# Operand transfers whose outermost dimension is 16 and 64 instead of 8 and 2, and a subtraction moved from VectorE to GpSimd

## The chip, the cores and the metric

The kernel runs on one core of a Trainium2 chip, in one launch. The metric is the device time in microseconds (us) of that launch; of several runs the median counts.

## What is computed

Sixteen images x of 64 channels and 128 x 128 pixels in float32 go through two layers, each with a group norm in front and a residual behind:

```python
x = x + L0(gn(x))        # pad, 4x4 convolution 64 -> 64, its weight made from small gate matrices
x = x + L1(gn(x), ...)

# L1:
x = conv1x1(x, w_in)                     # 64 -> 192 channels
xf = rfft2(x as 16x16 patches) * fft_w   # a filter for each channel and frequency
x = irfft2(xf)
x1, x3, x5 = x*w1, depthwise 3x3, depthwise 5x5
g = gelu(x1)
out = conv1x1(concat(g*x3, g*x5, x1), w_out)   # 576 -> 64 channels
```

Nearly all of the change lies in L1. Values are carried as a high float16 half and a low one (value minus high half); a product is three matmuls over these halves (`SPLITS`).

## The kernel before, in words

`stage0` builds weights, `stage1` does the first layer for all 16 images, `stage2` the second. In `stage2` each engine runs a program of its own, in the order written, and the engines meet only at semaphores. SyncE (SP) issues every DMA.

**Body.** After a prologue come 16 bodies, one for an image n (`bodies`). A body does three things beside each other: the **depthwise part** of image n, the **front** of image n+1 (a little of n's own at the start), and the **projection** of image n-1. Body 0 has no projection, body 15 has a front only in its first quarter, and after body 15 stands a **tail**, the projection of image 15 by itself. A body has 16 **halves** H (`halves`, by w, tr, h), a half has nine units v = 0..8. Three units make a step S.

**Depthwise part.** SP loads a tile `ct` of spatial data from the DRAM tensor Y (`tiles`, L738). For a unit, TensorE makes eight matmuls into `dw` (L1164) and every second unit an aligned copy into `mid` (L1149); ScalarE takes gelu of `mid` into `g` (L923), VectorE multiplies `g` by `dw` (L1038, `product`). After three units ScalarE writes the high half of `g` to `gs` (L929, `gates_high`), GpSimd the low half (L853, `gates_low`), and SP stores `gs` to the DRAM tensor Gd (L744). VectorE also builds the matmul weights `cw` (L987).

**Front.** The two PSUM banks `front` are one resource, handled in slots; a half has two slots, s0 at v = 0 and 3 and s1 at v = 5 and 8. In halves with F >= 1 (12 of 16) a slot is a chain: TensorE expands into `front` (L1123, v = 0 or 5); VectorE weighs it by the filter into `f32` (L1016, `weigh`); ScalarE writes the high half `fx[:, 0]` (L906, `filtered`, counts `ahi`); **VectorE writes the low half `fx[:, 1]` (L1023, `weighed_low`, counts `ready`)**; TensorE, which waits for `ready`, makes the inverse transform (L1133, v = 3 or 8); ScalarE copies the even part (L911); VectorE unfolds (L1029, L1030); only then may TensorE expand the next slot. ScalarE and GpSimd write the halves of the unfolded result to `y` (L917, and L848, `unfold_low`). SP stores `y` to Y (L729). With F = 0 (four halves) the chain is another one, and VectorE keeps both low halves there (L1005, L1009). GpSimd also writes low halves of the normed input (L842) in four halves, two of which have F = 3.

**Projection.** 48 steps for an image (`STEP_AT`: three in each half but the first, after v = 0, 5 and 8). A step t needs two operands from DRAM: `gt` from Gd (L757) and `yt` from Y (L759), each 128 partitions wide, in three buffers by k = t % 3. TensorE makes four matmuls with `yt` (L1179) and six with `gt` (L1183); both wait on the semaphore `d_in[k]`. SP issues the operands of step t+3 once `d_used[k]` tells that step t is done. After three steps VectorE adds `pd` to `res` (L1044). Which (row, channel) of Gd and Y lands on which partition is set by the access pattern on the DRAM side, and the weights `wg` and `w3` are laid out by the host in the same order.

Residuals and results move in transfers of 512 KB (`res` L766, `out` L773, `xin` L722).

Of the kernel before, what the change touches and what calls it, by code (L numbers as in the profile page):

```python
# [22 lines left out]
ALU = mybir.AluOpType  # L23
ACT = mybir.ActivationFunctionType

P = 128
C = 64
HW = 128
RP = HW // 2
HID = 192  # L30
# [549 lines left out]
def stage2(nc, a, N):  # L580

    ctx = ExitStack()
    with ctx:
# [130 lines left out]
        def _(sp):  # L714
# [32 lines left out]
            def operands(n, t):  # L747
                it, k = t // KC, t % KC
                if t == 0:
                    for b in range(3):  # L750
                        sp.wait_ge(g_out[b], (n + 1) * (32 * NG // 3))
                if t % 12 == 0:
                    residual_in(n, t // 12)
                sp.wait_ge(d_used[k], n * 16 + it + OPEN)
                sp.sem_inc(issued, 1)
                at = position(it)
                sp.dma_start(gt[k][:], dram(a["Gd"], (n % RING) * GDN + k * P * 32 * GW + at * 32 * GW,  # L757
                                            [[512 * GW, 8], [2 * GW, 16], [1, 2 * GW]])).then_inc(d_in[k], 16)
                sp.dma_start(yt[k][:], dram(a["Y1"], (n % RING) * Y1N + at * 2 * HID * Y1W + k * C * Y1W + 1 + TP,  # L759
                                            [[HID * Y1W, 2], [Y1W, C], [1, 32 * TP]])).then_inc(d_in[k], 16)  # L760
# [73 lines left out]
        def _(pool):  # L834
# [15 lines left out]

            def gates_low(n, S):
# [3 lines left out]
            def body(n, proj, after):  # L855
                for w, tr, h, has_front in halves(after):
# [3 lines left out]
                    for sub in range(3):  # L860
                        if first is not None and sub == 2:
                            norm(n + 1, first)
                        if has_front and F and sub:
                            unfold_low(fn, F, 4 * tr + 2 * h + sub - 1)
                        gates_low(n, 3 * H + sub)
                    if first is not None:
                        norm(n + 1, first + 1)
# [3 lines left out]
            for F in range(1, 3):  # L871
                for s in range(8):
                    unfold_low(0, F, s)
# [106 lines left out]
        def _(dve):  # L980
# [40 lines left out]
            def weighed_low(n, F, s):  # L1021
                dve.wait_ge(ahi, operand_no(n, F, s))
                nc.vector.tensor_tensor(fx[:, 1], f32[:], fx[:, 0], ALU.subtract).then_inc(ready, 1)  # L1023

# [21 lines left out]
            def body(n, proj, after):  # L1046
                for w, tr, h, has_front in halves(after):
# [3 lines left out]
                    for v in range(9):  # L1051
# [13 lines left out]
                        if has_front and F and v in (0, 5):  # L1065
                            weighed_low(fn, F, s)
# [13 lines left out]
            for F in range(1, 3):  # L1080
                for s in range(8):
                    weigh(0, F, s)
                    weighed_low(0, F, s)
# [207 lines left out]
def _layouts(x, L0_conv_gates, L1_conv_w_in, L1_conv_fft_w, L1_conv_w1, L1_conv_w3, L1_conv_w5, L1_conv_w_out):  # L1291
# [37 lines left out]
    d["w1c"] = w1.reshape(KC, C)[:, p % C].T  # L1329
# [5 lines left out]
    d["w3"] = np.concatenate([wx, wx])  # L1335
    d["wg"] = wg.transpose(2, 0, 3, 1, 4).reshape(P, KC, C)
# [22 lines left out]
```

## Time and profile before

| what | us |
|---|---|
| median of three runs | 13595.78 (13591.34 to 13631.33) |
| the profiled execution, time | 13601.37 |
| its span, first to last instruction | 13599.3 |
| TensorE busy | 8996.4 (66%) |
| VectorE, ScalarE, GpSimd busy | 5359.2, 3763.5, 3599.5 |
| granted TensorE clock, mean | 0.818 |
| DMA moved | 1915.94 MB, mean 141 GB/s |

The stretches of the span that are spoken of below: everything ahead of body 0 (0 to 2731 us, the first layer in most of it), body 0 (2731 to 3122), fourteen bodies of about 670 us each (3122 to 12519), body 15 (12519 to 13128) and the tail (13128 to the end). They are read from the 144 VectorE products L1038 of each body. Busy times are unions of an engine's instructions in a stretch; the idle time in front of an instruction is given with the engine or transfer that released it. In a table of windows, the DMA share is the mean busy share of the core's 16 DMA engines.

### The profile page before, as it was taken

What the parts mean: (1) busy time and instruction counts of PE and PEld (TensorE: products, weight loads), DVE (VectorE), ACT (ScalarE), POOL (GpSimd) and SP (SyncE); (2) the same over time, 40 slices, a digit from 0 to 9 for tenths busy, and PEclk for the clock granted to TensorE, in tenths of its full rate; (3) what the DMA queues carried; (4) which work ended last, traced back from release to release, by engine and by line L of the source; (5) the groups of instructions that cost most, each with busy time, mean ns of one, the idle gap of its engine ahead of it and who ended that gap; (6) DMA issues with size and microseconds to landing.
All of it is one profiled execution on the core that took longest, in us unless ns stands there. A gap on an engine that the chain in (4) does not pass through costs nothing.

```text
span 13599.3 us, 191789 instructions
## 1 busy us (share of the span) xinstructions
PE 8996.4 (66%) x68304; PEld 4847.9 (36%) x68304; DVE 5359.2 (39%) x7025; ACT 3763.5 (28%) x5412; POOL 3599.5 (26%) x2637
## 2 busy tenths in 40 slices
PE   3999999386656666666666666666666666666542
PEld 1444444353333333333333333333333333333210
DVE  2222222275444444444444444444444444444310
ACT  0111100253333333233333333333333333333210
POOL 1211211153232223222322322222322223222210
PEclk6999999698888787878887888787878888888765
DMA  8555553255555555555555555555556555556543
GB/s 74 90 96 94 91 99 62 49 147 158 156 161 157 158 161 161 154 160 159 159 158 160 160 158 161 157 159 157 161 157 162 156 159 156 162 157 162 156 130 102
DMA packets 1491694, 1915.94 MB, mean 141 GB/s; under 512 B 88513, under 2 KB 1138241, under 8 KB 1482497
## 3 DMA queue, kind: packets, MB, share of 16 engines
q1 hardware_dynamic: 1490816, 1904.55, 55.6%
q8 instruction: 514, 8.42, 0.3%
q14 instruction: 364, 2.97, 0.1%
HBM read 1130.35 MB, written 774.05 MB: 140 GB/s over the span
## 4 chain that ended last, share of the span: by engine, by line
issue 50%; POOL 17%; SPq 9%; DMA 2%; PE 2%; DVE 2%; ACT 1%; POOLq 0%; DVEq 0%; ACTq 0%
POOL gs L853 10%; POOL y L848 5%; POOL xn L842 2%; SPq L744 2%; DMA yt<-Y 2%; SPq L757 2%; SPq L738 2%; SPq L759 1%; SPq L766 1%; SPq L773 1%; PE dw L1164 1%; SPq L729 1%; PE front L1123 0%; DVE cw L987 0%; PE front L1133 0%
## 5 line engine op out<-in xcount | busy, mean ns | idle before, releaser
L1164 PE MATMUL dw<-ct,cw 128*128 128x363 f16 x18432 | 3600.8, 348 | 0.0
L853 POOL TENSOR_TENSOR gs<-g,gs 128x1090 f16<-128x1090 f32 x768 | 1778.6, 2316 | 5304.8 <-ACT gs L929 5304.8
L1179 PE MATMUL pd<-yt,c_W 128*64 128x512 f16 x3072 | 648.2, 511 | 3090.0 <-DMA yt<-Y 3090.0
L1164 PEld LDWEIGHTS dw<-ct,cw 128*128 128x128 f16 x18432 | 1803.7, 105 | 1672.9 <-issue 766.4
L1038 DVE TENSOR_TENSOR g<-dw,g 128x363 f32<-128x363 f32 x2304 | 1210.6, 531 | 2875.9 <-PE dw L1164 2366.2
L554 PE MATMUL psC<-xn,c_Wc 128*128 (+1 forms) x9216 | 2042.0, 384 | 133.3 <-DVE img L493 89.6
L923 ACT ACTIVATE g<-mid,c_w1g 128x363 f32<-128x363 f32 x2304 | 1171.8, 558 | 3155.6 <-PE mid L1149 3109.4
L848 POOL TENSOR_TENSOR y<-unfolded,y 128x512 f16<-128x512 f32 x768 | 1025.2, 1358 | 2208.6 <-ACT y L917 2208.6
L929 ACT ACTIVATE gs<-g 128x1090 f16<-128x1090 f32 x768 | 853.0, 1111 | 1857.4 <-DVE g L1038 1033.5
L554 PEld LDWEIGHTS psC<-xn,c_Wc 128*128 128x128 f16 x9216 | 902.4, 98 | 1261.4 <-issue 133.5
L1179 PEld LDWEIGHTS pd<-yt,c_W 128*64 128x64 f16 x3072 | 125.1, 123 | 3395.8 <-DMA yt<-Y 3071.1
L987 DVE TENSOR_TENSOR cw<-c_tabs,c_cmask 128x1024 f16<-128x1024 f16 x768 | 1266.9, 1650 | 0.0
L1149 PE MATMUL mid<-ct,c_sel 32*32 32x363 f16 x9216 | 648.3, 361 | 582.8 <-ACT g L923 582.5
L1183 PE MATMUL pd<-gt,c_Wg 128*64 128x512 f16 x4608 | 890.7, 507 | 0.0
L493 DVE TENSOR_TENSOR img<-psC,img 128x512 f32<-128x512 f32 x256 | 176.8, 691 | 1579.4 <-PE psC L554 1302.6
L1123 PE MATMUL front<-c_Win,xn 128*128 128x128 f16 x9216 | 665.5, 236 | 189.4 <-DVE unfolded L1030 153.3
L1016 DVE TENSOR_TENSOR f<-front,c_wf 128x512 f32<-128x512 f32 x768 | 492.6, 682 | 692.1 <-PE front L1123 691.6
L1023 DVE TENSOR_TENSOR fx<-f,fx 128x1024 f16<-128x1024 f32 x384 | 675.0, 1758 | 219.5 <-ACT fx L906 215.0
L1044 DVE TENSOR_TENSOR res<-pd,res 128x512 f32<-128x512 f32 x256 | 279.0, 1090 | 1205.4 <-PE pd L1183 1173.1
L1123 PEld LDWEIGHTS front<-c_Win,xn 128*128 128x128 f16 x9216 | 608.4, 107 | 319.9 <-DVE unfolded L1030 193.6
L1133 PE MATMUL front<-c_Bi,fx 128*128 128x128 f16 x9216 | 613.1, 226 | 128.7 <-DVE fx L1023 128.7
L401 POOL TENSOR_TENSOR xn<-raw,xn 128x2064 f16<-128x2064 f32 x64 | 254.7, 3980 | 1650.2 <-ACT xn L434 1646.4
(98 smaller groups left out, 5839.4 us busy)
## 6 DMA issues: line engine op xcount, KB each, us to landing
Gd<-gs SPq DMA_DIRECT2D x768, 545.0 KB, 14.0
gt<-Gd SPq DMA_DIRECT2D x768, 545.0 KB
ct<-Y SPq DMA_DIRECT2D x384, 562.0 KB, 18.5
Y<-y SPq DMA_DIRECT2D x192, 1056.0 KB, 16.4
yt<-Y SPq DMA_DIRECT2D x768, 264.0 KB
img<-in_x SPq DMA_DIRECT2D x32, 2048.0 KB, 24.4
raw<-in_x SPq DMA_DIRECT2D x64, 1024.0 KB, 18.1
xs<-img SPq DMA_DIRECT2D x32, 2048.0 KB, 18.9
```

What stands on the lines that cost most here:

```text
L554: last = nc.tensor.matmul(psC[:, p, :], a["Wc"][:, wi, si * 4 + kw, :], view(xn[b][:], di * (RP + 2) * FR_W + (c * 4 + si) * FR_W + kw, [[ ...
L848: last = nc.gpsimd.tensor_tensor(placed(s, 1, e), unfolded(e), placed(s, 0, e), ALU.subtract)
L853: nc.gpsimd.tensor_tensor(gs[S % 3][:, 1], g[S % 2][:], gs[S % 3][:, 0], ALU.subtract).then_inc(glo, 1)
L923: nc.scalar.activation(g[S % 2][:, b * NB:b * NB + NB], mid[:, (S * SUB + b) % 2, 0:NB], ACT.Gelu, scale=a["w1g"][:, S:S + 1]).then_inc(gl, 1)
L929: nc.scalar.activation(gs[S % 3][:, 0], g[S % 2][:], ACT.Copy).then_inc(ghi, 1)
L987: nc.vector.tensor_tensor(view(cw[S % 3][:], 0, [[128, 8], [4, 32], [1, 4]]), view(a["tabs"][:], S * 256, [[32, 8], [1, 32], [0, 4]]), vie ...
L1023: nc.vector.tensor_tensor(fx[:, 1], f32[:], fx[:, 0], ALU.subtract).then_inc(ready, 1)
L1038: nc.vector.tensor_tensor(g[S % 2][:, at], dw[:, b, 0:NB], g[S % 2][:, at], ALU.mult).then_inc(gate, 1)
L1123: last = nc.tensor.matmul(front[:, r, pw * 128:(pw + 1) * 128], view(xn[:], patch(di, s) + (pw * 2 + r) * 128, [[1, 128]]), a["Win"][:, wi ...
L1164: last = nc.tensor.matmul(dw[:, b, 0:NB], cw[S % 3][:, wi, q, :], view(ct[G % 3][:], s * Y1W + b * NB + (q // 2) * TP + q % 2, [[1, NB]]), ...
L1179: nc.tensor.matmul(pd[C * h:C * h + C, :], a["W3"][:, wi, k, :], view(yt[k][:], 16 * h * TP, [[TP, 16], [1, 32]]), start=(k == 0 and wi == ...
L1183: last = nc.tensor.matmul(pd[C * h:C * h + C, :], a["Wg"][:, wi, k, :], view(gt[k][:], di * GW + 16 * h * TP + at, [[TP, 16], [1, 32]]), s ...
```

## The change

Two edits, and what follows from the first in the host's layouts.

1. In `operands` (L757 to L760) the first two dimensions of the DRAM side are exchanged: `gt` is read as [16][8][2 rows of GW] and not [8][16][...], `yt` as [64][2][...] and not [2][64][...]. The destinations, the bytes, the length of each contiguous run and the issues' number and order stay. The data lands on other partitions, so the host lays `w1c`, `w3` and `wg` out in the new order.
2. `weighed_low` goes from VectorE's program to GpSimd's, with the same operands and semaphores. In a half with F >= 1 GpSimd's order was: gates 3H; unfold s0; gates 3H+1; [norm]; unfold s1; gates 3H+2; [norm]. It is now: low half of s0; gates 3H; gates 3H+1; [norm]; low half of s1; unfold s0; gates 3H+2; unfold s1; [norm]. On VectorE the instruction is taken out behind the product of v = 0 and of v = 5. In the prologue it stands ahead of the unfolding of the same slot.

```diff
--- before.py
+++ after.py
@@ -755,9 +755,9 @@
                 sp.sem_inc(issued, 1)
                 at = position(it)
                 sp.dma_start(gt[k][:], dram(a["Gd"], (n % RING) * GDN + k * P * 32 * GW + at * 32 * GW,
-                                            [[512 * GW, 8], [2 * GW, 16], [1, 2 * GW]])).then_inc(d_in[k], 16)
+                                            [[2 * GW, 16], [512 * GW, 8], [1, 2 * GW]])).then_inc(d_in[k], 16)
                 sp.dma_start(yt[k][:], dram(a["Y1"], (n % RING) * Y1N + at * 2 * HID * Y1W + k * C * Y1W + 1 + TP,
-                                            [[HID * Y1W, 2], [Y1W, C], [1, 32 * TP]])).then_inc(d_in[k], 16)
+                                            [[Y1W, C], [HID * Y1W, 2], [1, 32 * TP]])).then_inc(d_in[k], 16)
 
             def residual_in(n, i):
                 sp.wait_ge(r_out, (n * 4 + i - 1) * 32 + OPEN * 64)
@@ -848,6 +848,10 @@
                     last = nc.gpsimd.tensor_tensor(placed(s, 1, e), unfolded(e), placed(s, 0, e), ALU.subtract)
                 last.then_inc(ylo, 1)
 
+            def weighed_low(n, F, s):
+                pool.wait_ge(ahi, slot_no(n, F, s) + 1)
+                nc.gpsimd.tensor_tensor(fx[:, 1], f32[:], fx[:, 0], ALU.subtract).then_inc(ready, 1)
+
             def gates_low(n, S):
                 pool.wait_ge(ghi, n * 2 * NG + S + 1)
                 nc.gpsimd.tensor_tensor(gs[S % 3][:, 1], g[S % 2][:], gs[S % 3][:, 0], ALU.subtract).then_inc(glo, 1)
@@ -860,9 +864,13 @@
                     for sub in range(3):
                         if first is not None and sub == 2:
                             norm(n + 1, first)
-                        if has_front and F and sub:
-                            unfold_low(fn, F, 4 * tr + 2 * h + sub - 1)
+                        if has_front and F and sub != 1:
+                            weighed_low(fn, F, 4 * tr + 2 * h + sub // 2)
+                        if has_front and F and sub == 2:
+                            unfold_low(fn, F, 4 * tr + 2 * h)
                         gates_low(n, 3 * H + sub)
+                    if has_front and F:
+                        unfold_low(fn, F, 4 * tr + 2 * h + 1)
                     if first is not None:
                         norm(n + 1, first + 1)
 
@@ -870,6 +878,7 @@
                 norm(0, s)
             for F in range(1, 3):
                 for s in range(8):
+                    weighed_low(0, F, s)
                     unfold_low(0, F, s)
             bodies(pool, body)
 
@@ -1018,10 +1027,6 @@
                                                    view(a["wf"][:], mh * HID + (F - 1) * C, [[0, 8], [1, C]]), ALU.mult)
                 last.then_inc(fm, 1)
 
-            def weighed_low(n, F, s):
-                dve.wait_ge(ahi, operand_no(n, F, s))
-                nc.vector.tensor_tensor(fx[:, 1], f32[:], fx[:, 0], ALU.subtract).then_inc(ready, 1)
-
             def unfold(n, F, s):
                 dve.wait_ge(bhi, operand_no(n, F, s))
                 until(dve, ylo, filt_no(n, F, s))
@@ -1062,8 +1067,6 @@
                             else:
                                 spectrum_low(fn, s)
                         product(n, S, v % 3)
-                        if has_front and F and v in (0, 5):
-                            weighed_low(fn, F, s)
                         if v % 3 == 1 and (S + 2 < 2 * NG or after):
                             bands((S + 2) % (2 * NG), n * 2 * NG + S + 2)
                         t = STEP_AT.get((H, v))
@@ -1080,7 +1083,6 @@
             for F in range(1, 3):
                 for s in range(8):
                     weigh(0, F, s)
-                    weighed_low(0, F, s)
                     unfold(0, F, s)
             for S in range(2):
                 bands(S, S)
@@ -1326,14 +1328,14 @@
     tab = tab.reshape(NG, 4, 2, 16, 4, 32).transpose(3, 1, 0, 2, 4, 5).reshape(16, 1, 4, 2 * NG, 128)
     d["tab"] = np.broadcast_to(tab, (16, 2, 4, 2 * NG, 128)).reshape(P, 2 * NG, 128)
     w1 = np.asarray(L1_conv_w1).reshape(HID)
-    d["w1c"] = w1.reshape(KC, C)[:, p % C].T
+    d["w1c"] = w1.reshape(KC, C)[:, p // 2].T
     d["d_w1g"] = w1.reshape(NG, 4, 2)[:, p % 4].transpose(1, 0, 2).reshape(P, 2 * NG)
     d["win"] = np.asarray(L1_conv_w_in).reshape(HID, C)[:, perm].T.reshape(-1)
     d["wout"] = np.asarray(L1_conv_w_out).reshape(C, 3 * HID)[perm].T.reshape(-1)
     wg = d["wout"][:2 * HID * C].reshape(2, KC, 8, 8, C)
     wx = d.pop("wout")[2 * HID * C:].reshape(KC, C, C).transpose(1, 0, 2)
-    d["w3"] = np.concatenate([wx, wx])
-    d["wg"] = wg.transpose(2, 0, 3, 1, 4).reshape(P, KC, C)
+    d["w3"] = np.repeat(wx, 2, 0)
+    d["wg"] = wg.transpose(0, 3, 2, 1, 4).reshape(P, KC, C)
     phi, pos, neg = _basis()
     fw = np.asarray(L1_conv_fft_w).reshape(HID, 144)
     d["fw"] = np.stack([fw[:, pos], fw[:, neg]]).reshape(2, HID, 2, P).transpose(3, 2, 0, 1)
```

How the second edit stands in the instruction order. First GpSimd in a half with F = 2 of body 0, before (`gs` is `gates_low`, `y` is `unfold_low`):

```order
L853 TENSOR_TENSOR gs<-g,gs 128x1090 [waits gates_hi] x2
L848 TENSOR_TENSOR y<-unfolded,y 128x16x2x16 [waits y_hi] x2
L853 TENSOR_TENSOR gs<-g,gs 128x1090 [waits gates_hi]
L848 TENSOR_TENSOR y<-unfolded,y 128x16x2x16 [waits y_hi] x2
L853 TENSOR_TENSOR gs<-g,gs 128x1090 [waits gates_hi] x2
```

The half begins with the second instruction of the first row and ends with the first of the last. The same half after the change (L853 is now `weighed_low`, L857 `gates_low`):

```order
L853 TENSOR_TENSOR fx<-f,fx 128x1024 [waits operand_hi]
L857 TENSOR_TENSOR gs<-g,gs 128x1090 [waits gates_hi] x2
L853 TENSOR_TENSOR fx<-f,fx 128x1024 [waits operand_hi]
L848 TENSOR_TENSOR y<-unfolded,y 128x16x2x16 [waits y_hi] x2
L857 TENSOR_TENSOR gs<-g,gs 128x1090 [waits gates_hi]
L848 TENSOR_TENSOR y<-unfolded,y 128x16x2x16 [waits y_hi] x2
```

The low half of s1 stands behind the gates of step 3H+1, and each unfolding behind one more instruction than before. SP's order is the same row for row.

## Rows read from the trace of the kernel before

**Rows 1.** Waits of the whole span: waiting engine and line, releaser: us, times, longest.
```profile
PE pd L1179 <- DMA yt<-Y: 3090.0, 539, 29.5
```

**Rows 2.** Windows: body 0, 3, 15, tail. Length, busy per engine (instructions), PEclk, DMA share, GB/s.
```profile
2731.00:3122.00 391.00, 321.44 (x3181) 205.70 (x3180) 287.78 (x343) 218.13 (x328) 199.73 (x112) 0.94 0.55 147
4466.00:5132.00 666.00, 425.10 (x3685) 239.57 (x3682) 294.78 (x361) 218.07 (x328) 197.73 (x113) 0.81 0.58 160
12519.00:13128.00 609.00, 361.14 (x2439) 169.20 (x2437) 185.87 (x233) 139.65 (x213) 125.72 (x62) 0.77 0.54 153
13128.00:13599.00 471.00, 112.51 (x480) 35.97 (x480) 16.86 (x16) 0.00 (x0) 0.00 (x0) 0.50 0.37 103
```

**Rows 3.** Timeline, a projection step and an issue in a middle body: start, us, what.
```profile
8032.97 1.07 PE L1179 MATMUL pd<-yt,c_W 128*64 128x512 f16 x4 [10.56 <-DMA yt<-Y]
...
8038.36 12.47 SPq L738 DMA_DIRECT2D ct<-Y  x1
```

**Rows 4.** DMA issues in body 3: number, KB each, median us from issue to landing.
```profile
Gd<-gs SPq DMA_DIRECT2D x48, 545.0 KB, 14.2
gt<-Gd SPq DMA_DIRECT2D x48, 545.0 KB
Y<-y SPq DMA_DIRECT2D x13, 1056.0 KB, 16.8
ct<-Y SPq DMA_DIRECT2D x24, 562.0 KB, 18.8
yt<-Y SPq DMA_DIRECT2D x48, 264.0 KB
res<-xs SPq DMA_DIRECT2D x8, 512.0 KB, 14.0
xin<-xs SPq DMA_DIRECT2D x8, 512.0 KB, 15.1
out_dram<-res SPq DMA_DIRECT2D x8, 512.0 KB, 10.4
```

**Rows 5.** The same view of body 0.
```profile
Gd<-gs SPq DMA_DIRECT2D x48, 545.0 KB, 2.9
```

**Rows 6.** Windows of the products L1038 alone, the two groups of eight halves of body 0.
```profile
2731.00:2933.00 202.00, 37.61 (x73) 0.92 0.57 154
2933.00:3122.00 189.00, 36.87 (x72) 0.96 0.52 140
```

**Rows 7.** Timeline of body 0, slot s1 of a half with F = 2.
```profile
3076.74 1.06 ACT L906 ACTIVATE fx<-f 128x1024 f16<-128x1024 f32 x1 [3.02 <-DVE f L1016]
...
3077.83 1.23 DVE L1023 TENSOR_TENSOR fx<-f,fx 128x1024 f16<-128x1024 f32 x1 [0.68 <-ACT fx L906]
3078.59 1.11 ACT L929 ACTIVATE gs<-g 128x1090 f16<-128x1090 f32 x1
...
3079.11 1.51 PE L1133 MATMUL front<-c_Bi,fx 128*128 128x128 f16 x24 [0.79 <-DVE fx L1023]
3079.78 2.25 POOL L853 TENSOR_TENSOR gs<-g,gs 128x1090 f16<-128x1090 f32 x1 [3.24 <-ACT gs L929]
3079.86 3.25 DVE L987 TENSOR_TENSOR cw<-c_tabs,c_cmask 128x1024 f16<-128x1024 f16 x1
...
3086.53 2.25 POOL L848 TENSOR_TENSOR y<-unfolded,y 128x512 f16<-128x512 f32 x2 [4.49 <-ACT y L917]
```

**Rows 8.** Timeline, a projection step that found its operands landed.
```profile
8014.98 0.66 PE L1179 MATMUL pd<-yt,c_W 128*64 128x512 f16 x4
...
8015.48 0.83 PE L1183 MATMUL pd<-gt,c_Wg 128*64 128x512 f16 x6
```

**Rows 9.** Timeline of the prologue, a slot with nothing beside it.
```profile
2614.80 1.23 DVE L1023 TENSOR_TENSOR fx<-f,fx 128x1024 f16<-128x1024 f32 x1 [1.12 <-ACT fx L906]
```

**Rows 10.** Groups by line, whole span: busy us, mean ns.
```profile
L987 DVE TENSOR_TENSOR cw<-c_tabs,c_cmask 128x1024 f16<-128x1024 f16 x768 | 1266.9, 1650 | 0.0
L1023 DVE TENSOR_TENSOR fx<-f,fx 128x1024 f16<-128x1024 f32 x384 | 675.0, 1758 | 219.5 <-ACT fx L906 215.0
```

## The prediction

> **What bounds the kernel now.** I read the waits first. TensorE stood idle for 3090 us in front of the first projection matmul, each time until the `yt` transfer had landed [rows 1]: 23% of the span and the longest idle time of TensorE. The timeline shows such a stop, 10.56 us ahead of step work of about 2 us, and beside it SP held for 12.47 us in the issue of one `ct` load [rows 3]: the transfers ahead of it had not drained. Then the stretches [rows 2]. Body 0 does the same depthwise work and front as the others, but has no projection, and takes 391 us; body 3 takes 666 us. The projection's own matmuls cannot make up 275 us: a step whose operands had landed takes 0.50 + 0.83 = 1.33 us [rows 8], 48 of them 64 us. And a 545 KB store of `gs` lands in 2.9 us in body 0 [rows 5] but in 14.2 us in body 3 [rows 4], though the mean DMA share hardly differs, 0.55 and 0.58. In the tail nothing but operands and residuals moves, TensorE works 112.5 of 471 us, and still the share is only 0.37 [rows 2]. So something narrower than the 16 engines is full.
>
> I test one idea of what it is: a transfer is cut along its outermost dimension, 8 pieces for `gt` and 2 for `yt`. The busiest engines then carry, for an image, from the KB of [rows 4]: `gs` 48 x 545/16 = 1635; `ct` 24 x 562/16 = 843; `y` 12 x 1056/16 = 792 (12 belong to an image, one more fell into the window); the 24 transfers of 512 KB 768; `gt` 48 x 545/8 = 3270; `yt` 48 x 264/2 = 6336. Together 13644 KB in 666 us, 20.5 KB/us. In the tail they carry 3270 + 6336 + 16 x 512/16 = 10118 KB in 471 us, 21.5 KB/us. Two stretches with quite different traffic give one rate for one engine, so I take it that these engines are full all through bodies 1 to 15 and the tail. The Trainium skill, "DMA: Bandwidth & Descriptors", section "Why a DMA increments its semaphore by 16 and not by 1", states it as a rule: a copy uses the largest number of engines up to 16 that divides the slowest dimension of both sides. That would be 8, 2, and after the change 16 and 16. The two rates above agree with it.
>
> **The change, part by part.**
>
> *Transfers.* With 16 pieces each, an engine carries 6465 KB for an image, at 20.5 KB/us 315 us. The DMA share gives another floor, since it counts what the packets took: 0.58 x 666 = 386 us spread over all 16. I take 386 for the floor of a body; the operands and residuals are 386 - 0.55 x 391 = 171 us of it, and in the tail 0.37 x 471 = 174, the same work. 386 us is below body 0's 391, so the transfers leave the path that sets a body's end.
>
> *What is late next.* Body 0 shows the kernel without that wait: eight halves with F = 1 and 2 take 189 us, 23.6 each, the first eight 202 [rows 6]. There a slot's chain goes round TensorE, VectorE and ScalarE, and TensorE waits a little at its ends, 0.79 us in [rows 7].
>
> *Low half on GpSimd, F >= 1, 12 halves.* The instruction takes 1.23 us alone on VectorE [rows 9] and 1.76 us on average [rows 10]. GpSimd did 1090 columns of the same types in 2.25 us [rows 7], so 1024 take 2.11. In the prologue 16 slots stand in one chain with GpSimd free: 16 x (2.11 - 1.23) = 14 us. In a body the order costs more than the instruction. Slot s1 in [rows 7]: the high half is ready at 3077.80; VectorE had the low half at 3079.06 and the inverse began at 3079.11. Now GpSimd must first do the gates of the step, which wait for ScalarE's 3078.59 to 3079.70 and take to 3082.03; the low half ends at 3084.15: 5.1 us later. Slot s0 of the next half has the gates and the two unfolding instructions (2.25 us, [rows 7]) ahead of it; when I shift the same rows, it comes some 2.7 us later. Against this VectorE is freed of 2 x 1.76 us, and its `cw` that took 3.25 us beside GpSimd's work held the unfolding back by about 2; it takes 1.65 on average [rows 10]. I give back 3 us and take **+5 us a half**, with 0 (hidden or repaid) and +8 (nothing repaid) as ends. Two halves have the norm of GpSimd in front as well; that is within the ends.
>
> *Projection in a half.* Three steps of 1.33 us. Two of them stand between an expansion and its inverse, where TensorE now idles for GpSimd, so they cost nothing while that idle time is there; if it goes, they cost 2.7 us in its place. One is to pay, 1.4 us. In the four halves with F = 0 all three are, 4 us. VectorE's L1044 (16 in a body) lies beside.
>
> *The host's layouts* cost nothing on the device: the same shapes are loaded.
>
> **Sum**, against the profiled span:
> - ahead of body 0: 2731 + 14 = 2745
> - body 0: 391 + 12 x 5 = 451
> - bodies 1 to 14: 391 + 12 x (5 + 1.4) + 4 x 4 = 484, and 6 for transfers that land later than in body 0, since the share is 386/490 = 0.79 on average and Y's stores come in bursts: 490 each, 6860
> - body 15: four halves with front at 202/8 + 6.4 = 32, 127; twelve without: the transfers' floor, 0.54 x 609/16 = 20.6 us each, 247; together 374
> - tail: floor 174; TensorE's own 112.5 lies under it; 30 more for the first operands, the residuals' issue and the last store: 204.
>
> 2745 + 451 + 6860 + 374 + 204 = 10634 us. The profiled execution took 13601.37 us, 5.6 above the median of the three runs, and its span 13599.3, 3.5 above; so I predict **10630 us** for the median, 22% less.
>
> **Rivals.**
> 1. *The strided reads are slower.* Successive rows of `gt` on one engine now lie 512 GW elements, 1.1 MB, apart, where they were neighbours. For: nothing in the trace; the stores of Y also jump from row to row. Against: `yt` rows jumped already within its pieces. If operands and residuals take twice their 171 us, a body's floor is 215 + 342 = 557 and the tail's 348: 2745 + 451 + 14 x 557 + 500 + 350 = 11844 us. The Trainium skill, same page, section "Latency and other measured facts", bears on it: a row pitch of 4 MiB halved the rate of copies, one of 512 KiB did not. The trace shows no such pitch for `gt`.
> 2. *The same, and it decides: slower.* With operands and residuals at 666 - 215 = 451 us, 2.6 times their 171, the transfers bound a body as before. At three times a body takes 215 + 513 = 728 and the tail 513: 2745 + 451 + 14 x 728 + 671 + 513 = 14572 us.
> 3. *GpSimd's order costs more than +8.* The gates of 3H+1 wait for a product, which waits for a matmul, which waits for the slot; the stops could add up, with the norm in two halves. At a body of 600 us: 2750 + 480 + 14 x 600 + 420 + 230 = 12280 us.
> 4. *GpSimd's order costs nothing*, because VectorE, busy 288 of 391 us in body 0 [rows 2], was what the chain waited for. The projection fills TensorE's stops and a body takes some 400 us, close to body 0's 391 and to the floor: 2745 + 391 + 14 x 400 + 340 + 190 = 9266 us.
> 5. *The outermost dimension doesn't matter.* Then the rates agree by accident, the waits for `yt` stay and cover most of GpSimd's work: 13599 + 14 + 60 in body 0 = 13673 us, and less if VectorE's relief counts, about the same as before.
>
> **How the numbers follow.** Forecast, a body of 440 to 560 us (VectorE's relief pays nearly all; or +8 and landings of 30 us more): 0.79. Ends: 2745 + 400 + 14 x 440 + 350 + 190 = 9845 and 2750 + 470 + 14 x 560 + 400 + 260 = 11720. Rival 1: 0.06; 2: 0.02; 3: 0.06; 4: 0.04; 5: 0.03, of which 0.01 within 0.3%. The range of 8 in 10 leaves rivals 2 to 5 out and trims the ends: 9880 to 11700. A change of 0.3% (41 us) is about what can be told from none. Faster: 0.79 + 0.06 + 0.06 + 0.04 = 0.95; within 0.3%: 0.01; slower: 0.04.
>
> **What would show it.** The wait for `yt` falls from 3090 us to under 300. Stores of `gs` land in 3 to 6 us in all bodies. DMA bytes are the same, and share times span stays near 386 us a body (above 450: rival 1). TensorE's wait ahead of L1133 becomes the longest in bodies, released by GpSimd's low half, some 3 to 5 us for s1 and less for s0; none there means rival 4. The low half takes 2.1 us on GpSimd. The tail is 190 to 260 us; 471 would mean rival 5. The forecast is wrong if the middle bodies leave 440 to 560 us.

## The result, and the profile after

The changed kernel takes **10678.94 us** (median of 4 runs, 10673.38 to 10689.67) against 13609.28 us for the kernel before in the same comparison: ratio **0.7847**, 95% interval 0.7832 to 0.7862. The forecast was 10630, 0.5% below. The profiled execution spans 10678.3 us.

Stage by stage, from the products (now L1043) of each body:

| stretch | before | forecast | after |
|---|---|---|---|
| ahead of body 0 | 2731 | 2745 | 2750 |
| body 0 | 391 | 451 | 475 |
| bodies 1 to 14, each | 671 | 490 | 491 |
| body 15 | 609 | 374 | 364 |
| tail | 471 | 204 | 213 |

As in the stretches before, each body is counted from 11 us after its first product, in every run alike.

Windows of the changed kernel: ahead of body 0, body 0, body 3, body 15, tail (columns as in [rows 2]):

```profile
0.00:2750.00 2750.00, 2206.05 (x10642) 1048.45 (x10643) 700.83 (x1374) 351.23 (x279) 545.66 (x911) 0.89 0.53 81
2750.00:3225.00 475.00, 348.12 (x3174) 225.90 (x3175) 241.00 (x318) 216.70 (x324) 255.56 (x136) 0.86 0.45 122
4204.00:4698.00 494.00, 396.14 (x3655) 234.74 (x3654) 260.59 (x335) 218.75 (x327) 247.17 (x136) 0.89 0.89 216
10101.00:10465.00 364.00, 304.73 (x2468) 156.40 (x2465) 177.28 (x228) 139.68 (x214) 142.40 (x70) 0.92 0.97 256
10465.00:10679.00 214.00, 111.02 (x480) 35.24 (x480) 16.87 (x16) 0.00 (x0) 0.00 (x0) 0.52 1.00 226
```

The tail is the plainest row: TensorE has about the same work (111 us, before 112.5), and the DMA share went from 0.37 to 1.00. All 16 engines are now at work nearly throughout, so what this stretch needs next is fewer or quicker packets. Body 0, which has no operand transfers, got slower by 84 us: that is the second edit by itself.

The packets show directly on how many engines a transfer runs. Queue lines (packets, MB, share of 16 engines' span) of the kernel before, e4_gt16 (`gt` alone widened), e5_yt64 (`yt` alone) and the changed kernel:

```profile
q1 hardware_dynamic: 1490816, 1904.55, 55.6%
q1 hardware_dynamic: 1496960, 1904.57, 62.6%
q1 hardware_dynamic: 1501568, 1904.59, 75.9%
q1 hardware_dynamic: 1507712, 1904.62, 77.7%
```

The bytes of data stay, and the packets grow by 6144 = 768 x 8, by 10752 = 768 x 14, and by the sum of both. The packets that are added have 4 bytes each. So each of the 768 `gt` transfers got 8 more pieces and each of the 768 `yt` transfers 14 more: from 8 and 2 to 16 and 16.

The longest of what concerns us among the waits of the changed kernel:

```profile
PEld front L1135 <- POOL fx L853: 1174.9, 311, 12.1
...
PE front L1135 <- POOL fx L853: 1062.9, 301, 11.8
...
PE pd L1181 <- DMA yt<-Y: 384.9, 90, 24.3
```

The wait for `yt` fell from 3090 us [rows 1] to 385, 92 of them in the tail. TensorE's longest wait is now the one the change made, in front of the inverse transform, for GpSimd's low half: 301 times, 3.5 us each.

DMA issues in body 3 of the changed kernel, to be held against [rows 4]:

```profile
Gd<-gs SPq DMA_DIRECT2D x48, 545.0 KB, 6.7
gt<-Gd SPq DMA_DIRECT2D x48, 545.0 KB, 7.7
...
ct<-Y SPq DMA_DIRECT2D x24, 562.0 KB, 8.4
```

A store of `gs` lands in 6.7 us, not 14.2, though not in body 0's 2.9. Groups by line over the span (as in [rows 10]):

```profile
L996 DVE TENSOR_TENSOR cw<-c_tabs,c_cmask 128x1024 f16<-128x1024 f16 x768 | 1327.4, 1729 | 0.0
...
L853 POOL TENSOR_TENSOR fx<-f,fx 128x1024 f16<-128x1024 f32 x384 | 922.6, 2403 | 105.8 <-ACT fx L915 105.7
```

The low half takes 2.40 us on average on GpSimd, not 2.11, and VectorE's `cw` grew from 1.65 to 1.73. And a slot s1 in body 0 of the changed kernel, the counterpart of [rows 7]:

```profile
3167.46 1.06 ACT L915 ACTIVATE fx<-f 128x1024 f16<-128x1024 f32 x1 [2.15 <-DVE f L1025]
...
3169.32 1.11 ACT L938 ACTIVATE gs<-g 128x1090 f16<-128x1090 f32 x1
3170.51 2.25 POOL L857 TENSOR_TENSOR gs<-g,gs 128x1090 f16<-128x1090 f32 x1 [9.94 <-ACT gs L938]
3170.59 3.25 DVE L996 TENSOR_TENSOR cw<-c_tabs,c_cmask 128x1024 f16<-128x1024 f16 x1
3172.72 3.10 POOL L853 TENSOR_TENSOR fx<-f,fx 128x1024 f16<-128x1024 f32 x1
...
3175.87 2.74 PE L1135 MATMUL front<-c_Bi,fx 128*128 128x128 f16 x24 [5.77 <-POOL fx L853]
```

The high half is ready at 3168.52. GpSimd had then been idle for 8 us and stays so for 2 more, until the gates it must do first arrive; it does them, then the low half, and TensorE, idle for 5.77 us, starts 7.4 us after the high half was ready. In [rows 7] that was 1.3 us.

The stop costs once more in the matmuls behind it: the same 24 matmuls take 2.74 us here and 1.51 in [rows 7]. Windows of just these matmuls, here and there (PEclk is the third number from the end):

```profile
3175.90:3178.60 2.70, 2.70 (x28) 2.50 (x32) 0.00 (x0) 0.00 (x0) 2.13 (x2) 0.50 0.98 194
```

```profile
3079.10:3080.60 1.50, 1.49 (x28) 1.39 (x32) 1.50 (x3) 0.60 (x1) 0.82 (x1) 1.00 0.90 179
```

The granted clock is 0.50 (1.2 GHz) right behind the stop of 5.77 us, and 1.00 (2.4 GHz) in [rows 7], where TensorE had waited 0.79 us.

Last, what can still make operands late in the middle bodies. SP in body 3, at the end of a group of steps:

```profile
4381.17 13.04 SPq L773 DMA_DIRECT2D out_dram<-res  x2
4394.45 5.16 SPq L757 DMA_DIRECT2D gt<-Gd  x1
```

SP is held 13 us in the issue of two stores of results, and the operands' loads queue behind it. Before, a single load held it 12.47 us [rows 3]. Behind this hold TensorE did not wait for `yt`; that such holds make the waits that are left is likely, and not shown.

### The profile page after: what moved, and what is told of

Read it like the earlier page. It is cut to its first block, busy times and chain, and to the rows that moved or that the text cites. A ratio compares the mean times of both kernels' runs of the same rounds, so it can differ in the third digit from the quotient of the medians.

```text
span 10678.3 us, 192125 instructions
## 1 busy us (share of the span) xinstructions
PE 8504.9 (80%) x68304; PEld 4758.7 (45%) x68304; DVE 4822.1 (45%) x6641; ACT 3784.5 (35%) x5412; POOL 4402.5 (41%) x3021
## 4 chain that ended last, share of the span: by engine, by line
issue 40%; POOL 27%; PE 5%; DMA 2%; DVE 1%; ACT 1%; SPq 1%; POOLq 0%; ACTq 0%; DVEq 0%
POOL fx L853 8%; POOL gs L857 8%; POOL y L848 7%; POOL xn L842 3%; PE dw L1166 2%; DMA yt<-Y 2%; PE front L1135 1%; PE pd L1185 0%; PE front L1125 0%; SPq L757 0%; PE pd L1181 0%; ACT gs L938 0%; PE mid L1151 0%; DVE f L1025 0%; DMA xin<-xs 0%
## 5 line engine op out<-in xcount | busy, mean ns | idle before, releaser
L1166 PE MATMUL dw<-ct,cw 128*128 128x363 f16 x18432 | 3356.2, 331 | 0.0
L857 POOL TENSOR_TENSOR gs<-g,gs 128x1090 f16<-128x1090 f32 x768 | 1753.2, 2283 | 3853.1 <-ACT gs L938 3853.1
L1166 PEld LDWEIGHTS dw<-ct,cw 128*128 128x128 f16 x18432 | 1729.1, 101 | 1437.1 <-issue 593.5
L1043 DVE TENSOR_TENSOR g<-dw,g 128x363 f32<-128x363 f32 x2304 | 1213.6, 532 | 1503.9 <-PE dw L1166 1327.9
L1135 PE MATMUL front<-c_Bi,fx 128*128 128x128 f16 x9216 | 787.4, 260 | 1063.0 <-POOL fx L853 1062.9
L1135 PEld LDWEIGHTS front<-c_Bi,fx 128*128 128x128 f16 x9216 | 710.7, 119 | 1183.2 <-POOL fx L853 1174.9
L853 POOL TENSOR_TENSOR fx<-f,fx 128x1024 f16<-128x1024 f32 x384 | 922.6, 2403 | 105.8 <-ACT fx L915 105.7
L1181 PE MATMUL pd<-yt,c_W 128*64 128x512 f16 x3072 | 527.0, 425 | 395.6 <-DMA yt<-Y 384.9
L1034 DVE TENSOR_TENSOR unfolded<-even,front 128x512 f32<-128x512 f32 x384 | 264.0, 687 | 1214.5 <-ACT even L920 1088.7
L920 ACT ACTIVATE even<-front 128x512 f32<-128x512 f32 x384 | 226.7, 590 | 1460.1 <-PE front L1135 1460.1
L1185 PE MATMUL pd<-gt,c_Wg 128*64 128x512 f16 x4608 | 693.4, 411 | 0.0
L1125 PE MATMUL front<-c_Win,xn 128*128 128x128 f16 x9216 | 592.9, 222 | 69.4 <-DVE unfolded L1035 58.0
```

The costliest lines, as they stand in the source:

```text
L853: nc.gpsimd.tensor_tensor(fx[:, 1], f32[:], fx[:, 0], ALU.subtract).then_inc(ready, 1)
L857: nc.gpsimd.tensor_tensor(gs[S % 3][:, 1], g[S % 2][:], gs[S % 3][:, 0], ALU.subtract).then_inc(glo, 1)
L1043: nc.vector.tensor_tensor(g[S % 2][:, at], dw[:, b, 0:NB], g[S % 2][:, at], ALU.mult).then_inc(gate, 1)
L1135: last = nc.tensor.matmul(view(front[:, mh, :], pw * 4, [[16, 32], [1, 4]]), fx[:, di, mh, pw * 128:(pw + 1) * 128], a["Bi"][:, wi, mh, :] ...
L1166: last = nc.tensor.matmul(dw[:, b, 0:NB], cw[S % 3][:, wi, q, :], view(ct[G % 3][:], s * Y1W + b * NB + (q // 2) * TP + q % 2, [[1, NB]]), ...
L1185: last = nc.tensor.matmul(pd[C * h:C * h + C, :], a["Wg"][:, wi, k, :], view(gt[k][:], di * GW + 16 * h * TP + at, [[TP, 16], [1, 32]]), s ...
```

## The experiments

Theory A: a transfer is cut along its outermost dimension, and the fullest engine's load set the bodies; and GpSimd's order holds TensorE. Stretches are those of each profiled execution; body lengths are the mean of bodies 1 to 14, read from the products. Each ratio is against the kernel before on the same chip.

| run | us (median) | ratio, 95% interval | body 0 | bodies 1-14 | body 15 | tail |
|---|---|---|---|---|---|---|
| before | 13609.28 | 1 | 391 | 671 | 609 | 471 |
| after | 10678.94 | 0.7847, 0.7832-0.7862 | 475 | 491 | 364 | 213 |
| e1_transfers | 10029.36 | 0.7364, 0.7351-0.7376 | 391 | 453 | 351 | 214 |
| e2_gpsimd | 13802.81 | 1.0138, 1.0121-1.0155 | 475 | 677 | 600 | 470 |
| e3_order | 10101.88 | 0.7423, 0.7410-0.7435 | 413 | 455 | 351 | 209 |
| e4_gt16 | 12692.93 | 0.9322, 0.9303-0.9340 | 391 | 614 | 549 | 423 |
| e5_yt64 | 10616.40 | 0.7792, 0.7774-0.7809 | 392 | 488 | 402 | 258 |
| e6_gt_near | 9780.99 | 0.7183, 0.7170-0.7195 | 391 | 439 | 335 | 177 |
| e7_yt_near | 10017.53 | 0.7355, 0.7337-0.7373 | 392 | 453 | 351 | 214 |
| e8_yt_two | 10121.60 | 0.7436, 0.7422-0.7451 | 392 | 457 | 362 | 222 |
| e9_layout | 10041.93 | 0.7325, 0.7315-0.7336 | 394 | 456 | 342 | 175 |
| e10_pad | 10201.74 | 0.7449, 0.7432-0.7466 | 392 | 463 | 353 | 215 |
| e11_layout_order | 10104.35 | 0.7364, 0.7353-0.7376 | 415 | 457 | 340 | 177 |

The last three ran together on a chip on which the kernel before took 13715.39 us, 0.8% more; their times are compared by ratio.

### The transfers alone: e1_transfers

```diff
 # the kernel before, with the transfers and the host's layouts of the change;
 # weighed_low stays in VectorE's program
-   [[512 * GW, 8], [2 * GW, 16], [1, 2 * GW]]
+   [[2 * GW, 16], [512 * GW, 8], [1, 2 * GW]]
-   [[HID * Y1W, 2], [Y1W, C], [1, 32 * TP]]
+   [[Y1W, C], [HID * Y1W, 2], [1, 32 * TP]]
```

> The transfers with outermost 16 and 64 alone; the low half stays on VectorE. Theory A (GpSimd's order holds TensorE for about 5 us a half): the middle bodies fall from 491 to about 460 us, just above the 440 us that the packets take by the share of 0.89 in 494 us; body 0 is 391 again; 2736 + 391 + 14 x 460 + 355 + 214 = about 10130 us. Rival B (a body is now set by the transfers, whose share is 0.89, and GpSimd's work lies beside them): middle bodies stay at 488 to 494, total about 10600 us.

10029 us: faster than the whole change by 650 us. A has it 1% too high, B (a body set by the transfers' share) is out. The difference to the changed kernel adds up: 22 us ahead of body 0, 84 in it, 14 x 38 = 532 in the bodies, 13 in body 15, none in the tail. Windows of body 0, body 3 and the tail:

```profile
2728.00:3119.00 391.00, 319.89 (x3185) 205.27 (x3183) 289.53 (x344) 218.19 (x328) 200.37 (x112) 0.95 0.55 148
4027.00:4481.00 454.00, 383.73 (x3697) 228.46 (x3698) 296.79 (x362) 219.06 (x329) 202.09 (x114) 0.93 0.95 236
...
9813.00:10027.00 214.00, 109.53 (x480) 34.91 (x480) 16.86 (x16) 0.00 (x0) 0.00 (x0) 0.53 1.00 225
```

The tail is the changed kernel's to the microsecond. The share in a body is 0.95: without GpSimd's stops the transfers are close behind.

### GpSimd's part alone: e2_gpsimd

```diff
 # the changed kernel, with the transfers and the host's layouts of before
-   [[2 * GW, 16], [512 * GW, 8], [1, 2 * GW]]
+   [[512 * GW, 8], [2 * GW, 16], [1, 2 * GW]]
-   [[Y1W, C], [HID * Y1W, 2], [1, 32 * TP]]
+   [[HID * Y1W, 2], [Y1W, C], [1, 32 * TP]]
```

> The low half on GpSimd alone, transfers as before (outermost 8 and 2). Theory A: body 0 takes 475 us and not 391, the prologue 14 us more; the middle bodies, full of waits for the operands, cover most of it and gain at most 10 us each: 13700 to 13850 us. Rival B (the relief of VectorE repays it): body 0 at 391 to 400, total within 30 us of before. If the two edits needed each other, the sum of both single effects would miss the measured 2930 us by hundreds.

1.4% slower than before, as A has it. Windows of body 0 and body 3:

```profile
2752.00:3227.00 475.00, 348.47 (x3178) 226.63 (x3176) 242.63 (x319) 216.51 (x325) 255.38 (x136) 0.86 0.46 122
4579.00:5258.00 679.00, 428.28 (x3690) 243.47 (x3683) 256.78 (x338) 219.10 (x329) 245.52 (x136) 0.81 0.58 157
```

Body 0 pays the full 84 us; a middle body only about 6. In body 3 TensorE's wait for `yt` falls from 173 to 144 us, and its wait for the low half is 55 us where body 0 has 109: TensorE stood waiting for operands anyway. The two falls, 29 and 54 us, are about the 78 us that a middle body does not pay. The same edit costs 38 us a body once that cover is gone. The two single effects (-3587 and +187 us) miss the joint one (-2930) by 470 us: that is the cover.

### GpSimd's order by time: e3_order

```diff
-                        if has_front and F and sub != 1:
-                            weighed_low(fn, F, 4 * tr + 2 * h + sub // 2)
-                        if has_front and F and sub == 2:
-                            unfold_low(fn, F, 4 * tr + 2 * h)
+                        if has_front and F and sub == 1:
+                            unfold_low(fn, F, 4 * tr + 2 * h)
+                        if has_front and F and sub != 2:
+                            weighed_low(fn, F, 4 * tr + 2 * h + sub)
                         gates_low(n, 3 * H + sub)
```

> The changed kernel with GpSimd's order by time: low half of s0, gates 3H, unfold s0, low half of s1, gates 3H+1, gates 3H+2, unfold s1. Theory A (the order costs more than the instruction): the stop of TensorE ahead of the inverse of s1 goes, about 4 us in 12 halves; middle bodies 450 to 465, body 0 about 420, total 10150 to 10350 us. Rival B (transfers set the body): middle bodies stay near 490, only body 0 falls, total about 10620 us. Rival C (the instruction's length on GpSimd, not its place, is what costs): no change.

A is right, and the gain is beyond its range (10150 to 10350): 10102 us, 577 us faster than the change, with the same instruction on the same engine. The edit also moves the unfolding of s0 ahead of the gates. TensorE's wait in body 0 for the low half, of this kernel and then of the changed one:

```profile
PE front L1135 <- POOL fx L853: 52.2, 21, 4.1
```

```profile
PE front L1135 <- POOL fx L853: 109.4, 23, 9.8
```

The order accounts for 62 of body 0's 84 us; 22 are left for the engine (2.5 us there against 1.7) and whatever this order still costs. In the middle bodies the order is nearly all of it: 455 against 453 with the low half on VectorE.

### Each transfer widened alone: e4_gt16 and e5_yt64

Both are the kernel before with one of the two access patterns (and its host layout) exchanged.

```diff
 # e4_gt16
-   [[512 * GW, 8], [2 * GW, 16], [1, 2 * GW]]
+   [[2 * GW, 16], [512 * GW, 8], [1, 2 * GW]]
```

> Kernel before with only gt read with outermost 16; yt stays at 2. Theory A (a transfer is cut along its outermost dimension, and the fullest engine sets the body): the fullest engine carries 4038 + 1635 + 6336 = 12009 KB an image, at 20.5 to 21.5 KB/us 559 to 586 us; tail 8483 KB, 395 to 414 us; last body about 536: total 2731 + 391 + 14 x 573 + 536 + 404 = about 12080 us (11890 to 12280). Rival: yt alone is the wait (TensorE's idle time is put down to it), so no change, 13600 us. Rival: what counts is the sum over all engines, so no change either.

```diff
 # e5_yt64
-   [[HID * Y1W, 2], [Y1W, C], [1, 32 * TP]]
+   [[Y1W, C], [HID * Y1W, 2], [1, 32 * TP]]
```

> Kernel before with only yt read with outermost 64; gt stays at 8, the low half on VectorE. Theory A (cut along the outermost dimension, fullest engine sets the body): the fullest engines carry 4038 + 3270 + 792 = 8100 KB an image, at 20.5 KB/us 395 us and at most 440; that is under the 453 us of a body with both transfers widened, so total 10030 to 10250 us, and the tail stays at 205 to 250 us. Rival (both widenings are needed; gt on 8 engines is the next bound): bodies near 615 - 290 = 500 us or more, total above 10700 us.

Both go the way of A, and neither meets its number. `gt` alone gives 6.8%, where A gave 11%; `yt` alone gives 22%, but bodies of 488 us where A gave 453 at most. Body 3 and the tail of the first, then the tail and body 2 of the second:

```profile
4348.00:4965.00 617.00, 416.80 (x3682) 238.17 (x3680) 293.66 (x360) 217.69 (x328) 198.81 (x113) 0.84 0.67 173
12265.00:12688.00 423.00, 112.52 (x480) 36.16 (x480) 16.87 (x16) 0.00 (x0) 0.00 (x0) 0.50 0.47 114
```

```profile
10366.00:10624.00 258.00, 112.52 (x480) 36.02 (x480) 16.86 (x16) 0.00 (x0) 0.00 (x0) 0.50 0.72 187
3615.00:4105.00 490.00, 392.66 (x3692) 230.37 (x3690) 292.48 (x361) 218.18 (x328) 200.62 (x114) 0.89 0.86 218
```

The tail with `gt` widened: 8483 KB on the fullest engine in 423 us, 20.1 KB/us, near the 20.5 and 21.5 of the prediction. With `yt` widened: 3270 + 792 + 512 = 4574 KB in 258 us, only 17.7. So a rate by KB is not one number. The packets say why. Mean ns of a packet in the tails, from the records of the DMA engines; one of 2112 bytes is a row of `yt`, nearly all of 4360 bytes are rows of `gt`, those of 512 bytes are residuals and results:

| run | 2112 B | 4360 B | 512 B |
|---|---|---|---|
| before | 95 | 228 | 47 |
| e4_gt16 | 96 | 299 | 46 |
| e5_yt64 | 129 | 223 | 47 |
| e1_transfers | 140 | 301 | 42 |
| e6_gt_near | 94 | 211 | 42 |
| e9_layout | 92 | 213 | 41 |

The kinds cost differently by KB, and the fullest engine carries another mix in each run: mostly `yt` at first, mostly `gt` in e5_yt64. Its packets in a tail are 1024 of 512 bytes, 768 or 384 rows of `gt` (8 or 16 pieces) and 3072 or 384 rows of `yt` (2 or 16 pieces). At the means above they come to an estimated 515, 457, 270 and 212 us for the first four runs; the tails took 471, 423, 258 and 214. The estimates lie at or up to 9% above the tails, and fall with them. So the fullest engine sets the time in all four. The rival that only the sum over the engines counts is out: the bytes stayed, and the packets' times, added up over the engines, were larger in all three widened runs while the tail fell.

### Is it the number of pieces or the order of addresses: e8_yt_two

```diff
 # on e4_gt16; the wait on d_in counts 48 a step
-                sp.dma_start(yt[k][:], dram(a["Y1"], ... + at * 2 * HID * Y1W + k * C * Y1W + 1 + TP,
-                                            [[HID * Y1W, 2], [Y1W, C], [1, 32 * TP]]))
+                for h in range(2):
+                    sp.dma_start(view(yt[k][:], 0, [[1, 32 * TP]], C, C * h),
+                                 dram(a["Y1"], ... + (at * 2 + h) * HID * Y1W + k * C * Y1W + 1 + TP,
+                                      [[Y1W, C], [1, 32 * TP]]))
```

> gt with outermost 16, yt as two DMAs of 64 partitions with outermost 64 each, in the address order and on the partitions of the kernel before; low half on VectorE. Theory A (the number of pieces decides, not the order of the addresses): near the 10029 us of both widened, at most 60 us more for 48 more issues an image on SP. Rival (the exchange of the addresses' order is what helped): near the 12693 us of gt alone.

10122 us, a hundred more than with one transfer and 2570 less than with outermost 2. The addresses and partitions of `yt` are those of the kernel before; what differs from e4_gt16 is that each half is a transfer of its own with outermost dimension 64. That settles the cause for `yt`. For `gt` no run keeps the order of addresses and changes the pieces alone; but in its new order each packet takes longer (228 to 299 ns), so the order is not what gained the 6.8%. The 48 more issues an image cost 92 us in all, where at most 60 were expected; the bodies take 4 us longer each. Body 3 and the tail:

```profile
4034.00:4488.00 454.00, 376.42 (x3656) 224.39 (x3655) 290.83 (x357) 217.58 (x328) 199.03 (x112) 0.93 1.00 233
```

```profile
9886.00:10108.00 222.00, 112.22 (x480) 36.07 (x480) 16.86 (x16) 0.00 (x0) 0.00 (x0) 0.51 1.02 217
```

The rule that the prediction cited from the Trainium skill ("DMA: Bandwidth & Descriptors", section "Why a DMA increments its semaphore by 16 and not by 1") agrees with this run, and with the 8 and 14 added pieces counted in the packets above.

### The jumps: e6_gt_near, e7_yt_near, e9_layout, e10_pad

The packets take longer than forecast: share x time is 0.89 x 494 = 440 us in a body and 214 in the tail, where it was 386 and 174. Either the jumps between the rows of one engine, or 16 engines at work at once.

```diff
 # e6_gt_near, on e1_transfers: reads other elements of Gd than the projection needs
-   [[2 * GW, 16], [512 * GW, 8], [1, 2 * GW]]
+   [[2 * GW, P], [1, 2 * GW]]
```

> Both transfers widened, low half on VectorE, and gt read from 128 neighbouring rows with outermost 128 (other elements of Gd than the projection needs, same bytes and runs), so that no engine jumps by 1.1 MB. The tail of 214 us is at a DMA share of 1.00, against 0.37 x 471 = 174 us in the kernel before. Theory S (the jumps make the packets slow): tail 175 to 195 us, share x time of a middle body back from 431 to 390-410 us, total 9900 to 9980. Theory W (with 16 engines at work for the same transfer each packet takes longer, wherever it reads): tail 205 to 215 us, total within 30 us of 10029.

```diff
 # e7_yt_near, on e1_transfers: reads other rows of Y than the projection needs
-   at * 2 * HID * Y1W + k * C * Y1W + 1 + TP,  [[Y1W, C], [HID * Y1W, 2], [1, 32 * TP]]
+   at * 2 * HID * Y1W + k * 32 * Y1W + 1 + TP, [[Y1W, P], [1, 32 * TP]]
```

> The same for yt alone: 128 neighbouring rows of Y (other rows than the projection needs, same bytes and runs); gt stays with outermost 16. Theory S: tail 190 to 205 us. Theory W: 209 to 219 us, total within 30 us of 10029.

For `gt` it is the jumps, for `yt` not: 16 engines are at work in all of these. Body 3 and the tail with neighbouring rows of `gt`, then the tail with neighbouring rows of `yt`:

```profile
3950.00:4390.00 440.00, 379.28 (x3683) 225.69 (x3681) 293.11 (x360) 218.47 (x329) 201.60 (x112) 0.94 0.88 242
```

```profile
9600.00:9777.00 177.00, 85.41 (x480) 32.39 (x480) 16.86 (x16) 0.00 (x0) 0.00 (x0) 0.68 0.91 273
```

```profile
9811.00:10025.00 214.00, 111.37 (x480) 35.23 (x480) 16.86 (x16) 0.00 (x0) 0.00 (x0) 0.52 1.01 226
```

0.88 x 440 = 387 us, within 1 us of the forecast's floor, and the tail falls by 37 us. The total, 9781 us, is lower than the 9900 to 9980 expected. In the table of packets the jumps in `gt` slow the rows of `yt` beside them too, 140 against 94 ns. A version that computes the right thing with neighbouring rows lays Gd out by position:

```diff
 # e9_layout, on e1_transfers; wg in the host layout of before
-   store: (S // 2) * P * 4 * GW + (S % 2) * 2 * GW,  [[4 * GW, P], [1, 2 * GW]]
+   store: (S // 16) * P * 32 * GW + (S // 2 % 8) * 32 * GW + (S % 2) * 2 * GW,
+          [[256 * GW, 16], [4 * GW, 8], [1, 2 * GW]]
-   load:  ... + at * 32 * GW,  [[2 * GW, 16], [512 * GW, 8], [1, 2 * GW]]
+   load:  ... + at * 256 * GW, [[2 * GW, P], [1, 2 * GW]]
```

> Low half on VectorE; Gd laid out by (block, position) instead of by group, so that the 128 rows of a gt load are neighbours (outermost 128) and the store of gs makes the jumps, 16 pieces of 8 rows. If the jumps cost only where they are read (the stores of body 0 landed in 2.9 us with jumps of 8.7 KB between rows), this is the 9781 us of the run with neighbouring rows, within 30 us, and the fastest of all. If jumps cost between the 16 engines of a store as well, the gain of 250 us over 10029 is lost in part: 9850 to 10000 us.

Tail of e9_layout:

```profile
9864.00:10040.00 176.00, 81.37 (x480) 31.34 (x480) 16.87 (x16) 0.00 (x0) 0.00 (x0) 0.71 0.92 275
```

The tail's gain is all there, 176 us, but bodies stay at 456: ratio 0.7325 against e1_transfers' 0.7364, 0.5% better on different chips, and far from e6's 0.7183. Neither 9781 us within 30 nor, by time, 9850 to 10000 was met. Body 0, which stores `gs` and loads no `gt`, shows what the stores lost. Body 0 of e1_transfers is above (share 0.55, 148 GB/s); here is that of e9_layout:

```profile
2749.00:3143.00 394.00, 322.42 (x3184) 204.81 (x3183) 288.18 (x343) 218.59 (x328) 200.14 (x112) 0.94 0.66 147
```

A store's packet of 4360 bytes takes 240 ns there, against 178 in e1_transfers and 177 in e10_pad (below), which ran on the same chip as e9_layout: for the 6144 of a body 6144 x 62/16 = 24 us of all 16 engines. The jumps between the engines' pieces slow the stores, as the rival had it. Against e10_pad a body gains 7 us, half of the 14 between e1_transfers and e6_gt_near; how much of the rest is the chip is open. e6's loads also overlap from step to step; in the tail that is worth nothing, 176 and 177 us in the two.

```diff
 # e10_pad, on e1_transfers: pitch of the groups in Gd
-   512 * GW
+   528 * GW
```

> Both transfers widened, low half on VectorE, and the pitch between the groups in Gd 528 GW (1151040 bytes) in place of 512 GW (1116160 bytes, 17 x 64 KiB + 2 KiB). If the jumps are slow because their pitch lies near a multiple of a power of two, so that the eight rows of an engine and its neighbours meet in the same part of the memory, the tail falls from 214 to under 190 us and the total to 9780 to 9900. If any jump is as slow, whatever its pitch: tail 209 to 219 us and total within 30 us of 10029.

The tail stays at 215 us, and the bodies take 463 on that chip. The tail is as the second forecast has it; the total is not (10202 us, by ratio 1.2% above e1_transfers), and whether the chip or the pitch makes that is open. So the pitch's nearness to a power of two is not the cause (for this one other pitch); a load that jumps by 1.1 MB is slower at either. The prediction cited the Trainium skill ("DMA: Bandwidth & Descriptors", section "Latency and other measured facts") for pitches of 4 MiB and 512 KiB; no run here has those.

### Both together: e11_layout_order

The Gd layout of e9_layout with the GpSimd order of e3_order.

> The Gd layout with neighbouring rows, and the low half on GpSimd in the order by time. With the order by time the low half on GpSimd cost 72 us in all (10102 against 10029), of which 22 in body 0 and 16 in the prologue. As the transfers press less now, the middle bodies show more of GpSimd's 2.1 to 2.4 us: 9850 to 10000 us. Rival: VectorE's relief now counts, and it is the fastest of all, below 9780.

10104 us, above the 9850 to 10000 expected: slower than e9_layout by 0.6% on the same chip, the two intervals apart, of which 21 us are body 0 and 23 ahead of it. VectorE's relief is not worth an instruction on GpSimd in either order.

## Why the prediction was right, and where it was not

- **What bounded the kernel**: right. The stops for `yt` came from transfers cut into 2 and 8 pieces; the packet counts show the pieces, e8_yt_two shows the effect for `yt` with its addresses kept, e1_transfers gives the size of both.
- **One rate for one engine** (20.5 and 21.5 KB/us): it held for the kernel before and the tail of e4_gt16 (20.1), and is wrong as a constant, since the kinds of packets differ. For e4's bodies it gave 573 us where 614 were measured, and e5's tail moved only 17.7 KB/us. That the two rates of the prediction agree is in part luck; it needed them only for the claim that the bound goes away.
- **The floor of 386 us**: mis-sized. It took the packets' time as unchanged; it is 440. Rival 1 had named the reason, the jumps in `gt`, at 2.0 times for operands and residuals; in the tail it is 214/174 = 1.23. It did not decide a body, which took 491 us, but it set the tail.
- **Low half on GpSimd, +5 us a half**: in body 0 it was 84/12 = 7.0, within the ends of 0 and +8 and 40% above the value taken. The delay of s1, worked out as 5.1 us, was 6.0 in the slot shown (7.35 - 1.31). The stops as a whole were sized about right: TensorE's idle time in body 0 grew from 70 to 127 us, 4.8 a half. What the prediction put at nothing is the clock. TensorE's busy time grew by the other 27 us, at a mean granted clock of 0.86 and not 0.94, and most of it is in the matmuls behind the stops. Body 0 before, then after:

```profile
L1133 PE MATMUL front<-c_Bi,fx 128*128 128x128 f16 x576 | 36.6, 220 | 16.8 <-DVE fx L1023 16.8
L1123 PE MATMUL front<-c_Win,xn 128*128 128x128 f16 x576 | 42.7, 239 | 33.2 <-DVE unfolded L1030 32.0 <-DVE xn L1009 1.2
```

```profile
L1135 PE MATMUL front<-c_Bi,fx 128*128 128x128 f16 x576 | 61.4, 299 | 109.4 <-POOL fx L853 109.4
L1125 PE MATMUL front<-c_Win,xn 128*128 128x128 f16 x562 | 35.8, 220 | 1.6 <-DVE xn L1018 1.2 <-DVE unfolded L1035 0.2
```

- The waits ahead of the inverse grew by 93 us (7.7 a half, near the +8 with nothing repaid) and those ahead of the expansion fell by 32 (2.6 a half, near the 3 given back). Whether they fell because VectorE was relieved, or because TensorE itself came later, no run separates.
- **The 6 us for later landings**: mis-sized. In body 3 of the changed kernel TensorE waits 20.7 us for `yt`. **The projection's part**: right in kind, and larger than forecast. Its steps fill the stops for GpSimd, which are 61.5 us in body 3 and 109.4 in body 0; the forecast let 12 x 2.7 = 32 us of them be filled, and it was 48.

```profile
PE front L1135 <- POOL fx L853: 61.5, 17, 11.7
...
PE pd L1181 <- DMA yt<-Y: 20.7, 3, 13.5
```

- So **the 490 us of a middle body was right as a sum of terms that erred against each other**, and that it met 491 within 1 us is luck. Body 3 took 494: 24 too little for GpSimd as body 0 has it, 15 too little for the late operands, and 33 too much for the projection (12 x 1.4 + 4 x 4), whose busy time, 48 us, is just what the stops lost. Without GpSimd's part the prediction's own terms, with no stops to fill, give 391 + 64 + 6 = 461 us; e1_transfers has 453.
- Prologue 14 us forecast, 19 measured; tail 204 forecast (174 + 30), 213 measured, but for another reason than the 30 us added: share 1.00. Body 15 within 10 us.
- Signs to look for: the wait for `yt` (under 300 us said, 385 found) and the landing of `gs` (3 to 6 us said, 6.7 found) missed their bounds. With neighbouring rows of `gt` (e6_gt_near) the landing is 5.4 us, inside its bound, but the wait for `yt` is 431 us, in a kernel without the stops for GpSimd: quicker packets alone do not bring that one down.

## What to carry to other kernels

Look at the outermost dimension of both sides of every DMA: where the DMA share is far below 1 and an engine still waits for a transfer, divide each transfer's bytes by its number of pieces (here its outermost dimension, 16 at most) and add them up for the fullest engine. When a helper instruction goes to another in-order engine, look at its place in that engine's order before its length (577 us against 73 here): put it where its operand is ready, not behind one that comes later. Here a long stop of TensorE was paid twice, in the idle time and in the clock of the matmuls behind it. And test each half of a combined edit alone: here one half gained 3587 us and the other lost 650 of them, which the 22% of the whole hides.

## What the runs showed of the hardware that was not expected

- The same 48 loads of 128 x 4360 bytes, with the same `yt` beside them, take a tail of 214 us when an engine's rows lie 1.1 MB apart, and 176 when they are neighbours; with `yt` rows it makes no difference (214 in both).
- It is the packets that take longer: 299 to 301 ns for 4360 bytes instead of 211 to 228, with `yt` on 2 engines (e4_gt16) or on 16 (e1_transfers). With all 16 engines on both loads and no jumps (e6_gt_near) they take 211.
- Stores pay for jumps too: in body 0 a packet of `gs` takes 178 ns when the engines' pieces are neighbours (e1_transfers), and 240 when the 16 pieces lie 558 KB apart (e9_layout), though an engine's own rows have the same pitch in both.
- The number of engines on a transfer can be counted from the packets: 768 transfers that went from 8 to 16 pieces added 6144 packets of 4 bytes, 768 that went from 2 to 16 added 10752.
- Behind a stop of 5.77 us the 24 matmuls of the inverse ran at a granted clock of 0.50 and took 2.74 us; behind one of 0.79 us they ran at 1.00 and took 1.51.
- SP can be held 12 to 13 us in the issue of one or two transfers, before [rows 3] and after alike, and what it would have issued next comes late by that much. That those ahead had not drained is the likely reason; no run tests it.
